# A vision-transformer block on one core: normed rows turned whole and split out of PSUM, router columns beside the gate's, Silu for every unit

## The chip, the core and the metric

The kernel runs on one core of one Trainium2 chip. The metric is the device time of the core in microseconds, the median of several runs. Five engines take part: TensorE (PE, with its weight loads shown as PEld), VectorE (DVE), ScalarE (ACT), GpSimd (POOL) and SyncE (SP), the last for DMA issues only. Each engine works through its own instructions in program order; they wait for each other by semaphores.

## What is computed

The reference is a patch embedding, one attention layer of a linear kind and a mixture of experts. Sixteen images of 3x96x96 give 37 tokens each, 592 in all, of width 192. Cut to what matters:

```python
embeds = einsum('bsp,pd->bsd', patches, W) + b + pos          # 768 -> 192, plus a class token
h  = layernorm(x)                                             # (x - mean) / sqrt(var + 1e-5)
qkv = h @ w_qkv.T                                             # 12 heads of 16
q, k = q / max(sum_tokens|q|, eps), k / max(sum_tokens|k|, eps)
out = q @ (k.T @ v);  x = x + out @ w_proj.T + b_proj
h2 = layernorm(x)
scores = sigmoid(h2 @ router_w.T + router_b)                  # 16 experts in 4 groups
# best 2 groups by the sum of their 2 best, best 4 experts in them, weights normed, times 2.5
h = silu(h2 @ gWg + gbg) * (h2 @ gWu + gbu);  moe = sum_e c_e (h @ gWd + gbd)
shared = (silu(h2 @ sWg + sbg) * (h2 @ sWu + sbu)) @ sWd + sbd
y = x + moe + shared
```

## The kernel before

The 592 tokens lie in five tiles of up to 128 rows (the last has 80). Everything that decides the choice of experts is computed at nearly full precision from a cheaper number format: a value is split into a high half and a low half, and a product of normed rows with weights is the sum of five matmuls (`product`, L432): high and low weights times the high halves, high weights times the low halves, for 128 rows of the width and for the other 64, where high and low halves share one matmul. In `xT` part 0 is the high half of the first 128 columns, part 2 their low half, and part 1 holds the other 64: low halves in partitions 0 to 63, high halves in 64 to 127.

A tile is normed and turned in this way, once before the attention (tiles 0 to 4) and once behind it (tiles 5 to 9 in the numbering of the code). DVE takes sums (`norm`, L1079 to L1099): statistics, variance plus epsilon. POOL raises it to the power -0.5 (`root_of`, L958). DVE makes one Newton step of it, the reciprocal deviation, and writes the normed row to `normed`. ACT copies it into the high half (`high_of`, L745). POOL writes the low half by two subtractions (`low_tok`, L964 and L966). PE turns three pieces of 128 columns (`turn`, L477). ACT takes the three out of PSUM in one pass of 384 columns into `xT` (`take_xT`, L751).

The first half of the program goes: embedding (L457), turns, `kv` and `qk` products, outer products per three images (`outer`), masks on DVE (L1160), `attend` (L544, one small matmul per image, then ACT copies the result to `attn`, L791), `project` (L562). Two warming matmuls stand behind the last `attend` (`keep_warm(2, 5)`).

The second half works in steps. The hidden layer is cut into 14 blocks of up to 128 units (block 1 has 64), the tokens into parts of 256 and 336. A unit is a block and a part: PE makes the gate product and the up product (`gate`, `up`, 10 matmuls). For the first five units ACT makes a sigmoid and DVE multiplies it by the gate (`sigmoid`, `gated`), from unit 5 on ACT makes Silu at once (`silu`). DVE multiplies by the up product (`times_up`). The first five blocks are done for part 0 in steps 0 to 4 and for part 1 in steps 5 to 9. Two products of 16 columns give the router's logits (`router(0)` in step 2, `router(1)` in step 5), their sigmoids are turned in step 6, and DVE and POOL choose experts from there. The weights of the blocks arrive in chunks of two, are split into a high half by ACT and a low half by POOL (L945) or DVE (L1287), eight slots deep. The second halves of the down products run from step 13 on.

The order on each engine is written by hand, step by step. Three things around the change matter. On POOL the low halves of moe blocks 2 to 5 stand ahead of `root_of(5)`. On SP the transfers that lay out masks and projection weights (`lay_out`) stand behind the first three chunks of moe weights. In the first half DVE's part of the weights' low half (`low_xw_1`, L1114) stands ahead of `norm(embedded, new=3, old=2)`.

## Time and profile before

| what | us |
|---|---|
| median of 3 runs | 112.34 (112.27 to 113.39) |
| the profiled execution, whole | 112.28 |
| its span, first to last instruction | 110.5 |
| PE busy | 104.8 |
| DVE busy | 75.8 |
| ACT busy | 54.8 |
| POOL busy | 34.5 |
| moe weights: from issue to landing, median | 4.3 |

The table is read so: the span is shorter than the execution, since the time that starts and ends the program lies around it. Busy time of an engine says how much of the span it had an instruction running. Matmuls overlap, so that a row's length is the time to the end of its last matmul and the cost of one is the distance between two starts.

### The profile page before, as it was taken

How to read it: one execution, taken by the hardware profiler on the slowest of the kernel's cores; microseconds unless marked ns; L12 is line 12 of the kernel's file. 1: busy time of each engine (PE TensorE's matmuls, PEld its weight loads, DVE VectorE, ACT ScalarE, POOL GpSimd, SP SyncE). 2: the span in 40 equal slices, each digit the busy share in tenths (PEclk: the TensorE clock that was granted, in tenths of full speed). 3: DMA queues.
4: the chain of work that ended last, by engine and by line, in shares of the span. 5: the costliest groups of instructions: out<-in, count | busy, mean ns of one | idle time of the engine just before them, and what ended most of it. 6: DMA issues, size and time to landing. Idle time of an engine off the chain costs nothing.

```text
span 110.5 us, 2164 instructions
## 1 busy us (share of the span) xinstructions
PE 104.8 (95%) x709; PEld 95.5 (86%) x709; DVE 75.8 (69%) x238; ACT 54.8 (50%) x127; POOL 34.5 (31%) x70
## 2 busy tenths in 40 slices
PE   6899999999999999989999999999999999999970
PEld 2379979889977977978899999999999999999960
DVE  0047999868707679696382699779998888837650
ACT  0050544994497043466877786548646464413000
POOL 6002697539759856344246200000000000000000
PEclk9999999999999999999999999999999999999998
DMA  2999489970060660000006001878992000000023
GB/s 49 381 397 367 137 253 403 354 297 5 3 193 0 188 194 3 0 0 0 6 0 190 3 0 19 232 236 255 256 273 72 0 0 0 0 0 6 0 71 96
DMA packets 7373, 13.64 MB, mean 123 GB/s; under 512 B 1425, under 2 KB 4146, under 8 KB 7234
## 3 DMA queue, kind: packets, MB, share of 16 engines
q1 hardware_dynamic: 5410, 11.52, 33.4%
q10 hardware_dynamic: 1952, 1.98, 5.4%
q8 instruction: 6, 0.10, 0.4%
q14 instruction: 5, 0.04, 0.1%
HBM read 13.01 MB, written 0.49 MB: 122 GB/s over the span
## 4 chain that ended last, share of the span: by engine, by line
PE 65%; DVE 7%; POOL 7%; DMA 7%; ACT 4%; ACTq 4%; issue 2%; DVEq 0%
PE ps L432 40%; PE ps L660 8%; PE ps L665 7%; DMA xw_raw<-in_x_w 7%; POOL moe_lo L945 4%; PE ps L662 4%; ACTq L344 3%; PE ps L477 2%; PE ps L526 2%; POOL xw_lo L945 1%; ACT v_tok L784 1%; ACTq L353 1%; DVE h_tok L1130 1%; DVE stats L1079 1%; PE ps L528 1%
## 5 line engine op out<-in xcount | busy, mean ns | idle before, releaser
L432 PE MATMUL ps<-xT,moe_hi 128*128 128x256 f32 (+3 forms) x168 | 39.8, 305 | 0.3 <-DVE hid L1231 0.2
L432 PE MATMUL ps<-xT,moe_lo 128*128 128x256 f32 (+3 forms) x112 | 32.5, 298 | 0.0
L432 PEld LDWEIGHTS ps<-xT,moe_hi 128*128 128x128 f32 (+1 forms) x168 | 28.2, 184 | 1.3 <-issue 0.4
L811 ACT ACTIVATE wide<-ps,small_sb 128x336 f32<-128x336 f32 (+2 forms) x23 | 11.8, 515 | 18.1 <-PE ps L432 17.9
L432 PEld LDWEIGHTS ps<-xT,moe_lo 128*128 128x128 f32 (+1 forms) x112 | 20.7, 185 | 0.1
L1231 DVE SCALAR_TENSOR_TENSOR wide<-ps,small_sb,wide 128x256 f32<-128x256 f32 (+1 forms) x18 | 9.3, 518 | 5.9 <-PE ps L432 5.5
L660 PE MATMUL ps<-down_sides,hid_hi 128*128 128x384 f32 (+1 forms) x45 | 13.2, 353 | 0.0
L662 PE MATMUL ps<-down_sides,hid_lo 128*128 128x192 f32 (+1 forms) x45 | 11.3, 251 | 0.0
L945 POOL TENSOR_TENSOR moe_lo<-moe_raw,moe_hi 128x512 fp32r<-128x512 f32 (+1 forms) x8 | 9.5, 1205 | 5.5 <-ACT moe_hi L761 5.5
L457 PE MATMUL ps<-patch_sb 128*128 128x192 f32 (+1 forms) x60 | 10.6, 331 | 0.5 <-DMA patch_sb<-in_patches 0.4
L457 PEld LDWEIGHTS ps<-patch_sb 128*128 128x128 f32 (+1 forms) x60 | 9.4, 182 | 1.7 <-DMA patch_sb<-in_patch_w 0.9
L958 POOL TENSOR_TENSOR root<-root,half_power 128x1 f32<-128x1 f32 (+1 forms) x10 | 5.7, 574 | 11.3 <-DVE root L1091 11.3
L665 PE MATMUL ps<-patch_sb,hid 128*128 128x192 f32 (+3 forms) x50 | 8.6, 326 | 0.0
L761 ACT ACTIVATE moe_hi<-moe_raw 128x512 fp32r<-128x512 f32 (+1 forms) x14 | 8.3, 607 | 0.0
L660 PEld LDWEIGHTS ps<-down_sides,hid_hi 128*128 128x128 f32 (+1 forms) x45 | 8.1, 180 | 0.1
L662 PEld LDWEIGHTS ps<-down_sides,hid_lo 128*128 128x128 f32 (+1 forms) x45 | 8.2, 182 | 0.0
L665 PEld LDWEIGHTS ps<-patch_sb,hid 128*128 128x128 f32 (+3 forms) x50 | 7.9, 182 | 0.1
L1160 DVE TENSOR_TENSOR wide<-ps,blocks 128x384 f32<-128x384 f32 (+3 forms) x12 | 4.5, 416 | 4.9 <-PE ps L528 4.2
L745 ACT ACTIVATE split_tok<-normed 128x192 fp32r<-128x192 f32 (+1 forms) x10 | 3.6, 363 | 8.2 <-DVE normed L1099 8.2
L1264 DVE TENSOR_TENSOR hid_lo<-hid,hid_hi 128x256 fp32r<-128x256 f32 (+1 forms) x18 | 7.5, 457 | 0.0
L834 ACT ACTIVATE hid_hi<-hid 128x256 fp32r<-128x256 f32 (+1 forms) x18 | 7.4, 444 | 0.2
L751 ACT ACTIVATE xT<-ps 128x384 fp32r<-128x384 f32 (+1 forms) x10 | 4.7, 466 | 4.0 <-PE ps L477 4.0
(115 smaller groups left out, 184.7 us busy)
## 6 DMA issues: line engine op xcount, KB each, us to landing
moe_raw<-in_moe_w SPq DMA_DIRECT2D x7, 512.0 KB, 4.3
patch_sb<-in_down_w SPq DMA_DIRECT2D x1, 1344.0 KB, 6.9
patch_sb<-in_patches ACTq DMA_DIRECT2D x5, 192.0 KB, 5.6
patch_sb<-in_patch_w SPq DMA_DIRECT2D x2, 288.0 KB, 4.1
patch_sb<-c_dram SPq DMA_DIRECT2D x2, 222.0 KB, 3.3
xw_hi<-c_dram SPq DMA_DIRECT2D x2, 222.0 KB, 4.9
small_sb<-in_small SPq DMA_DIRECT2D x1, 422.5 KB, 3.4
patch_sb<-in_patches ACTq DMA_DIRECT2D x1, 384.0 KB, 7.6
```

The lines of the kernel that those rows point to most:

```text
L432: last = pe.matmul(o, a, b, start=(i == 0), stop=(i == len(terms) - 1))
L457: last = pe.matmul(ps[0:n, t % 2, 0:D], tile[:, k, :], patch_w[:, k, :], start=(k == 0), stop=(k == PATCH_K - 1))
L660: pe.matmul(o, hid_hi[:, k, a:a + n], down_sides[:, m - SHARED_MB, :], start=False, stop=(m == SPLIT_MB - 1), skip_group_check=True)
L662: last = pe.matmul(o[:, 0:D], hid_lo[:, k, a:a + n], down_sides[:, m - SHARED_MB, 0:D], start=False, stop=False, skip_group_check=True)
L665: last = pe.matmul(o[:, 0:D], hid[0:r, m % BLOCK_SLOTS, a:a + n], down_raw[0:r, m, :], start=(m == 0), stop=(m == MB - 1), skip_group_chec ...
L761: act.activation(moe_hi[:, m % MOE_SLOTS, 0:w], moe_raw[:, c % RAW_SLOTS, a:a + w], ACT.Copy).then_inc(s_moe_hi, 1)
L811: act.activation(prod[0:r, u % T_SLOTS, 0:n], gate_ps(u), ACT.Silu, bias=col("gate_b")[0:r, m:m + 1]).then_inc(s_silu, 1)
L834: act.activation(hid_hi[:, m % HALF_SLOTS, a:a + n], hid[:, m % BLOCK_SLOTS, a:a + n], ACT.Copy).then_inc(s_hid_hi, 1)
L945: pool.tensor_tensor(o, x, hi.bitcast(f32), ALU.subtract).then_inc(done, 1)
L958: pool.tensor_tensor(root[0:n, t, 1:2], root[0:n, t, 0:1], half_power[0:n, :], ALU.pow).then_inc(s_root, 1)
L1231: dve.scalar_tensor_tensor(out=made(u), in0=up_ps(u), scalar=col("up_b")[0:r, m:m + 1], in1=prod[0:r, u % T_SLOTS, 0:n], op0=ALU.add, op1= ...
L1264: dve.tensor_tensor(hid_lo[:, k, a:a + n], hid[:, m % BLOCK_SLOTS, a:a + n], hid_hi[:, k, a:a + n].bitcast(f32), ALU.subtract).then_inc(s_ ...
```

## The change

Norm, turn and split. DVE ends at the Newton step, with a scale and a bias per row (`root` columns 4 and 5). ACT writes the normed row from `h_tok` or `h2_tok` by Identity with that scale and bias (`norm_of`). PE turns the whole row in two pieces of 128 columns (columns 0 to 127 and 64 to 191). ACT takes both out of PSUM in one pass of 256 columns, which makes the high halves (`take_xT`). DVE makes the low halves by subtracting them from PSUM (`low_xT`, two operations per tile, the second over 64 partitions), and the first products of a tile wait for it at their third matmul only.

Router. The 16 router columns are put beside the 64 gate columns of block 1 in `moe_raw`, by chunk 0's own four transfers (`load_first_chunk`), and block 1 comes first in each part (`FIRST_BLOCKS`). Both router products are gone. The score is tanh of half the logit, turned as before and brought to 0.5 + 0.5 t by DVE.

Silu serves every unit; `sigmoid` and `gated` are gone.

Order. On SP `lay_out` stands ahead of the moe weights. On PE turn(2) stands ahead of kv(0), turn(5) ahead of project(2), and the warming matmuls are gone. attend(1,1) writes its first three images to a bank of their own, and ACT copies them apart. On POOL `root_of(5)` stands ahead of the split of block 5.

```diff
@@ the units
+FIRST_BLOCKS = [SHARED_MB - 1] + [m for m in range(EARLY) if m != SHARED_MB - 1]
+UNITS = [(m, j) for j in range(2) for m in FIRST_BLOCKS] + [(m, j) for m in range(EARLY, MB) for j in range(2)]
+XW_COLUMNS = [(D, D + MAIN, TAIL), (D + TAIL, D, MAIN), (2 * D, 2 * D, D), (0, 0, D)]
+XW_SPLITS = [(D, 2 * D), (0, D)]
@@ SP
+            def load_first_chunk():
+                at = 512 * ROUTER_BLOCK
+                up_at, up_n = up_columns(ROUTER_BLOCK)
+                sides = moe_raw[:, 0, at:at + 2 * GATE_AND_ROUTER].rearrange("p (i e) -> p i e", i=2)
+                sp.dma_start(sides[:, :, 0:HALF],
+                             moe_w[:, at:at + 2 * HALF].rearrange("p (i e) -> p i e", i=2)).then_inc(s_moe_in[0], 16)
+                sp.dma_start(sides[:, :, HALF:GATE_AND_ROUTER], x_w[:, :, 3 * D:XW]).then_inc(s_moe_in[0], 16)
...
+            lay_out()
             for c in range(CHUNKS):
@@ PE
             def product(o, hi, lo, x, tokens_are_weights=False, lows=0):
                 for i, (w, part) in enumerate(terms):
+                    if i == 2 and lows:
+                        pe.wait_ge(s_xT_lo, lows)
@@ turn
-                pe.wait_ge(s_tok_hi, t + 1)
-                pe.wait_ge(s_tok_lo, t + 1)
+                pe.wait_ge(s_normed, t + 1)
-                for i in range(3):
+                for i, c in enumerate((0, TAIL)):
@@ gate
                 if u == 0:
                     pe.wait_ge(s_xT, NT + 2)
+                    pe.wait_ge(s_attn_taken, 5)
                 if j == 1:
-                    pe.wait_ge(s_xT, 2 * NT)
+                    pe.wait_ge(s_xT_lo, 2 * NT)
+                if u >= 2 and UNITS[u - 2][0] == ROUTER_BLOCK:
+                    pe.wait_ge(s_scoresT, UNITS[u - 2][1] + 1)
@@ ACT
+            def norm_of(t):
+                n = TILES[t % NT][1]
+                h = h_tok if t < NT else h2_tok
+                act.wait_ge(s_rstd, t + 1)
+                if t >= 3:
+                    act.wait_ge(s_turned, t - 2)
+                act.activation(normed[0:n, t % 3, :], h[0:n, t % NT, :], ACT.Identity, scale=root[0:n, t, 4:5],
+                               bias=root[0:n, t, 5:6]).then_inc(s_normed, 1)
...
+                act.activation(xT[:, 0:2, a:a + n], turned[:, :, 0:n], ACT.Copy).then_inc(s_xT, 1)
@@ the order of ACT around the second turns
-            high_of(7)
-            sigmoid(0)
-            sigmoid(1)
+            norm_of(7)
+            silu(0)
+            scores_of(0)
+            silu(1)
             take_xT(7)
@@ DVE
+            def low_xT(t):
+                a, n = TILES[t % NT]
+                b = turn_bank[t]
+                dve.wait_ge(s_xT, t + 1)
+                dve.tensor_tensor(xT[:, 2, a:a + n], ps[:, b, 0:n], xT[:, 0, a:a + n].bitcast(f32), ALU.subtract)
+                dve.tensor_tensor(xT[0:TAIL, 1, a:a + n], ps[TAIL:128, b, 128:128 + n],
+                                  xT[TAIL:128, 1, a:a + n].bitcast(f32), ALU.subtract).then_inc(s_xT_lo, 1)
@@ the order of DVE
+            norm(embedded, new=3, old=2)
+            low_xT(0)
+            image_columns()
             low_xw_1()
-            norm(embedded, new=3, old=2)
-            image_columns()
-            norm(embedded, new=4, old=3)
+            norm(embedded, new=4, old=3, between=(1, 2))
...
             norm(attended, new=NT + 2)
-            norm(attended, new=NT + 3, old=NT + 2)
-            gated(0)
+            low_xT(NT)
+            norm(attended, new=NT + 3, old=NT + 2, between=(NT + 1,))
             norm(attended, new=NT + 4, old=NT + 3)
             times_up(0)
-            gated(1)
             norm(attended, old=NT + 4)
...
-                if 2 <= step < SILU_FROM:
-                    gated(step)
+                if 2 <= step < NT:
+                    low_xT(NT + step)
```

How the instructions of PE stand from the end of attend(1,1) to the first gate product (L439 is the warming matmul, L562 the projection, L477 the turn, L432 a product), before:

```order
L439 MATMUL ps<-idle 128x512 x2
L562 MATMUL ps<-w_out,attn 128x192 [waits s_h2,s_attn_taken]
L562 MATMUL ps<-w_out,attn 128x192
L477 MATMUL ps<-small_sb,split_tok 128x128 [waits s_tok_lo,s_tok_hi]
L477 MATMUL ps<-small_sb,split_tok 128x128 x2
L562 MATMUL ps<-w_out,attn 128x192 [waits s_h2,s_attn_taken]
L562 MATMUL ps<-w_out,attn 128x192
L477 MATMUL ps<-small_sb,split_tok 128x128 [waits s_tok_lo,s_tok_hi]
L477 MATMUL ps<-small_sb,split_tok 128x128 x2
L562 MATMUL ps<-w_out,attn 80x192 [waits s_h2,s_attn_taken]
L562 MATMUL ps<-w_out,attn 80x192
L432 MATMUL ps<-xT,moe_hi 128x256 [waits s_xT,s_h2,s_moe_lo,s_moe_hi]
```

The same place of PE in the change (L508 is the turn, L599 the projection, L464 a product):

```order
L508 MATMUL ps<-small_sb,normed 128x128 [waits s_normed]
L508 MATMUL ps<-small_sb,normed 128x128
L599 MATMUL ps<-w_out,attn 128x192 [waits s_h2,s_attn_taken]
L599 MATMUL ps<-w_out,attn 128x192
L599 MATMUL ps<-w_out,attn 128x192 [waits s_h2,s_attn_taken]
L599 MATMUL ps<-w_out,attn 128x192
L508 MATMUL ps<-small_sb,normed 128x128 [waits s_normed]
L508 MATMUL ps<-small_sb,normed 128x128
L599 MATMUL ps<-w_out,attn 80x192 [waits s_h2,s_attn_taken]
L599 MATMUL ps<-w_out,attn 80x192
L464 MATMUL ps<-xT,moe_hi 80x256 [waits s_attn_taken,s_xT,s_h2,s_moe_lo,s_moe_hi]
L464 MATMUL ps<-xT,moe_lo 80x256
```

The first turn now leads, the projections of tiles 2 and 3 stand together behind it, a turn has two transposes, and the gate's third matmul, which comes next, waits for `s_xT_lo`.

On DVE, for the tiles behind the attention, before (L1130 adds the projection to the row, L1079 to L1099 are the norm of the new tile and of the one before):

```order
L1130 TENSOR_TENSOR h_tok<-ps,h_tok 128x192 [waits s_hb,s_proj]
L1079 BN_STATS stats<-h_tok 128x6 [waits s_h2]
L1082 TENSOR_SCALAR root<-root 128x1 [waits s_root]
L1085 BN_AGGR mean_var<-stats 128x2 [waits s_dve]
L1088 TENSOR_SCALAR root<-root 128x1 [waits s_dve]
L1091 TENSOR_SCALAR root<-mean_var 128x1 [waits s_dve]
L1094 TENSOR_SCALAR root<-root 128x1 [waits s_dve]
L1099 TENSOR_SCALAR normed<-h_tok,mean_var,root 128x192 [waits s_dve,s_tok_lo]
L1221 SCALAR_TENSOR_TENSOR wide<-ps,small_sb,sig_g 128x256 [waits s_sig,s_gate]
```

And in the change, from the low halves of tile 5 on (L1111 and L1112 are the two subtractions):

```order
L1111 TENSOR_TENSOR xT<-ps,xT 128x128 [waits s_xT]
L1112 TENSOR_TENSOR xT<-ps,xT 64x128
L1143 TENSOR_TENSOR h_tok<-ps,h_tok 128x192 [waits s_hb,s_proj]
L1085 BN_STATS stats<-h_tok 128x6 [waits s_h2]
L1111 TENSOR_TENSOR xT<-ps,xT 128x128 [waits s_xT]
L1112 TENSOR_TENSOR xT<-ps,xT 64x128
L1090 TENSOR_SCALAR root<-root 128x1 [waits s_root]
L1093 BN_AGGR mean_var<-stats 128x2 [waits s_dve]
L1096 TENSOR_SCALAR root<-root 128x1 [waits s_dve]
L1099 TENSOR_SCALAR root<-mean_var 128x1 [waits s_dve]
L1102 TENSOR_SCALAR root<-root 128x1 [waits s_dve]
L1103 TENSOR_SCALAR root<-root,mean_var 128x1
```

The normed row and the gate's multiplication are gone from DVE. The low halves of tiles 5 and 6 stand in front of and inside the norm of tile 8.

## Rows read from the trace of the kernel before

**Rows 1.** The page: busy time, share, instructions; granted clock in 40 slices.

```profile
PE 104.8 (95%) x709; PEld 95.5 (86%) x709; DVE 75.8 (69%) x238; ACT 54.8 (50%) x127; POOL 34.5 (31%) x70
...
PEclk9999999999999999999999999999999999999998
```

**Rows 2.** The chain that ended last, in order of time: start, length, what.

```profile
77.33 1.20 PE ps L432 x10
...
79.91 1.57 PE ps L432 x10
```

**Rows 3.** Timeline of PE, 48 to 57 us: start, length, instructions, idle before.

```profile
52.01 0.32 PE L432 MATMUL ps<-xT,xw_hi 128*16 128x336 f32 x1
...
52.77 0.32 PE L432 MATMUL ps<-xT,moe_hi 128*128 128x336 f32 x1
```

**Rows 4.** Groups of instructions by line and shape: busy us, mean ns, idle before.

```profile
L477 PE MATMUL ps<-small_sb,split_tok 128*128 128x128 f32 x24 | 4.0, 276 | 0.3 <-POOL split_tok L966 0.2
...
L745 ACT ACTIVATE split_tok<-normed 128x192 fp32r<-128x192 f32 x8 | 2.9, 362 | 7.4 <-DVE normed L1099 7.4
...
L811 ACT ACT_TABLE_LOAD x1 | 1.3, 1283 | 0.0
...
L1160 DVE TENSOR_TENSOR wide<-ps,blocks 128x128 f32<-128x128 f32 x1 | 0.3, 292 | 0.2 <-PE ps L528 0.2
```

**Rows 5.** Timeline of PE, 12 to 19 us.

```profile
13.66 2.11 PE L457 MATMUL ps<-patch_sb 128*80 128x192 f32 x12
15.97 0.52 PE L477 MATMUL ps<-small_sb,split_tok 128*128 128x128 f32 x3 [0.20 <-POOL split_tok L966]
16.24 0.42 PE L432 MATMUL ps<-xw_hi,xT 128*112 128x384 f32 x1
...
17.53 0.42 PE L432 MATMUL ps<-xw_hi,xT 128*112 128x384 f32 x1
```

**Rows 6.** Timeline of PE, 36 to 44 us.

```profile
39.48 0.60 PE L439 MATMUL ps<-idle 128*128 128x512 bf16 x2
40.24 0.92 PE L562 MATMUL ps<-w_out,attn 128*128 128x192 f32 x4 [0.16 <-ACT attn L791]
...
43.47 0.36 PE L432 MATMUL ps<-xT,moe_hi 128*128 128x256 f32 x1
```

**Rows 7.** Timeline of DVE, 41 to 44 us.

```profile
41.20 0.36 DVE L1130 TENSOR_TENSOR h_tok<-ps,h_tok 128x192 f32<-128x192 f32 x1 [0.39 <-PE ps L562]
...
42.20 0.15 DVE L1091 TENSOR_SCALAR root<-mean_var 128x1 f32<-128x1 f32 x1
...
43.02 0.27 DVE L1082 TENSOR_SCALAR root<-root 128x1 f32<-128x1 f32 x1
...
43.84 0.38 DVE L1099 TENSOR_SCALAR normed<-h_tok,mean_var,root 128x192 f32<-128x192 f32 x1
```

**Rows 8.** Timeline of ACT, 24 to 52 us.

```profile
24.95 0.64 ACT L761 ACTIVATE moe_hi<-moe_raw 128x512 fp32r<-128x512 f32 x1
...
39.53 0.36 ACT L745 ACTIVATE split_tok<-normed 128x192 fp32r<-128x192 f32 x1 [0.58 <-DVE normed L1099]
...
51.00 0.37 ACT L751 ACTIVATE xT<-ps 128x240 fp32r<-128x240 f32 x1 [0.65 <-PE ps L477]
```

**Rows 9.** Timeline of SP's queue: start, time of the issues, transfers.

```profile
13.58 1.40 SPq L392 DMA_DIRECT2D moe_raw<-in_moe_w  x3
```

**Rows 10.** Timeline of DVE, 12 to 19 us.

```profile
13.67 0.56 DVE L1114 TENSOR_TENSOR xw_lo<-xw_raw,xw_hi 128x400 fp32r<-128x400 f32 x1
14.15 0.35 DVE L1122 TENSOR_TENSOR h_tok<-ps,small_sb 128x192 f32<-128x192 f32 x1
...
15.29 0.21 DVE L1094 TENSOR_SCALAR root<-root 128x1 f32<-128x1 f32 x1
...
15.86 0.43 DVE L1169 TENSOR_REDUCE in_image<-small_sb 128x3 f32<-128x111 f32 x2
```

**Rows 11.** Timeline of POOL, 30 to 40 us.

```profile
32.79 4.97 POOL L945 TENSOR_TENSOR moe_lo<-moe_raw,moe_hi 128x512 fp32r<-128x512 f32 x4 [1.25 <-ACT moe_hi L761]
```

More of the change, by code:

```diff
@@ L682, in _ @@
             turn(1)
+            turn(2)
             kv(0)
-            turn(2)
             kv(1)
@@ L716, in _ @@
                 if step == 2:
-                    router(0)
                     turn(7)
@@ L722, in _ @@
                     turn(9)
-                if step == 5:
-                    router(1)
                 if step == 6:
@@ L815, in scores_of @@
                 a, n = PARTS[j]
-                act.wait_ge(s_logits, j + 1)
-                act.activation(scoresT[:, a:a + n], ps[0:EXPERTS, 7 if j == 0 else 4, 0:n], ACT.Sigmoid,
-                               bias=col("router_b")[0:EXPERTS, :]).then_inc(s_scoresT, 1)
+                u = UNITS.index((ROUTER_BLOCK, j))
+                act.wait_ge(s_gate, u + 1)
+                if j == 0:
+                    act.wait_ge(s_half_b, 1)
+                act.activation(scoresT[:, a:a + n], ps[HALF:GATE_AND_ROUTER, gate_bank(u), 0:n], ACT.Tanh,
+                               bias=half_b[HALF:GATE_AND_ROUTER, :], scale=0.5).then_inc(s_scoresT, 1)
             def high_down(i):
@@ L853, in _ @@
             act.wait_ge(s_idle, 1)
-            act.activation(sig_g[:, 0, 0:1], idle[:, 0:1], ACT.Sigmoid)
+            act.activation(table[:, :], idle[:, 0:1], ACT.Silu)
             def high_xw(i):
@@ L890, in _ @@
             high_down(0)
-            take_attn(1, 0)
-            high_of(5)
-            take_attn(1, 1)
-            high_of(6)
+            act.wait_ge(s_small, 16)
+            act.activation(half_b[HALF:GATE_AND_ROUTER, :], col("router_b")[0:EXPERTS, :], ACT.Copy,
+                           scale=0.5).then_inc(s_half_b, 1)
+            take_attn(1, 0, 6)
+            take_attn(1, 1, 5, (0, FIRST_IMAGES))
+            norm_of(5)
+            take_attn(1, 1, 7, (FIRST_IMAGES, HALF_I))
             take_xT(5)
+            norm_of(6)
             take_xT(6)
-            high_of(7)
-            sigmoid(0)
-            sigmoid(1)
+            norm_of(7)
+            silu(0)
+            scores_of(0)
+            silu(1)
             take_xT(7)
-            high_of(8)
-            sigmoid(2)
-            scores_of(0)
-            high_of(9)
-            take_xT(8)
+            norm_of(8)
+            silu(2)
+            norm_of(9)
             for step in range(STEPS):
-                if 3 <= step < SILU_FROM:
-                    sigmoid(step)
-                if SILU_FROM <= step < NU:
+                if step < NU and UNITS[step] == (ROUTER_BLOCK, 1):
+                    scores_of(1)
+                if 3 <= step < NU:
                     silu(step)
@@ L1067, in link, with norm @@
                 dve.wait_ge(s_dve, mark(ins))
-            def norm(h, new=None, old=None):
+            def norm(h, new=None, old=None, between=()):
                 if new is not None:
@@ L1079, in norm @@
                     a = mark(dve.bn_stats(stats[0:n, new % 2, :], row))
+                for t in between:
+                    low_xT(t)
                 if old is not None:
```

207 lines of the change are left out of this document (87 added, 120 removed).

## Prediction

> **What bounds the kernel now.** I read the page first: TensorE is busy 95% of the span, and its granted clock is full in every slice but the last [rows 1]. A busy PE is not by itself the bound, so I went to the chain that ended last. From about 51 us to the end it is PE work with no wait in it, and two of its pieces give the unit of everything below: ten matmuls of 256 columns take 1.20 us, ten of 336 take 1.57 us [rows 2], so one product (five matmuls) costs 0.60 or 0.78 us. Back there a microsecond is won only by taking matmuls away or by arriving earlier. Before that the chain jumps between DVE, ACT and POOL. I looked there for the places where PE ends a wait, on the timelines: 12 to 18 us (first turns), and 39 to 53 us (second turns, first units). Between 18 and 39 us PE has no wait that the change touches, so a start moved at 18 us moves 39 us alike.
>
> **What is removed from PE.** Both router products: 0.60 and 0.78 us; the second one's rows say the same, 52.01 to 52.77 [rows 3]. One of three transposes in ten turns: three take 0.52 us to the end of the last, one takes 0.276, so one more is (0.52-0.276)/2, some 0.1 each and 1.0 in all [rows 4, 5]. The two warming matmuls, at 39.48, lay in a wait: the projection behind them began 0.16 after them because ACT's copy of attn was late [rows 6]. The router columns beside the 64 gate columns cost nothing, since they widen the stationary side and the moving side stays 256 or 336. Were all of this on the path it would give 2.4 us plus the waits. What decides is when the turned rows and their low halves arrive.
>
> **What is added.** DVE no longer writes the normed row (0.38 us, 43.84 [rows 7]) but one more 1-element operation of 0.1 to 0.2, and, per tile, two subtractions out of PSUM. None is in the trace. The nearest row is a 128x128 product out of PSUM at 292 ns alone [rows 4]; two in a row overlap, so I take 0.45 to 0.47 for the pair. Bounds: 0.35 if they overlap more, 0.6 if they don't at all. Against them stand five multiplications of the gate (about 0.47 each) that Silu takes over, so DVE has the same load in another place. ACT's norm pass takes the place of its copy, same shape, 362 ns [rows 4]; the take of the turned tile shrinks from 384 to 256 columns, and a 240-column one took 0.37 [rows 8], so 0.38. I take the norm with its scale and bias at 0.36, bounds 0.36 and 0.45.
>
> [...]
>
> The chain for one tile is shorter: rstd, ACT 0.36, turn, ACT 0.38, then the first two matmuls of a product may go. POOL's low halves drop out. POOL's xw_lo pieces come 0.8 us or more earlier for the same reason. The second table load goes (1.28 us on ACT [rows 4]); it stands behind the last turn and nothing of PE waited for it, so zero. The tanh instead of sigmoid is the same operation on 16 rows, zero.
>
> **Queues.** On SP the six layout transfers now stand ahead of moe chunk 0, and chunk 0 is four transfers, not one. It was issued at 13.58 [rows 9]; six transfers and four more at some 0.5 us each put its last issue near 18.3 and its landing, with 4 to 5 us, near 23. ACT's first split of it ran at 24.95 [rows 8], so about 2 us of cover remain. If this cover were gone, ACT would stand with copy_q and the k_tail copy behind it. The mask on DVE, which waits for the layout, gains.
>
> **Stretch 12 to 18 us.** Before, PE ran embed(4) from 13.66, turn(1) at 15.97 after a 0.20 wait, kv(0) at 16.24, kv(1) at 17.53 [rows 5]. Now turn(0) is 0.1 shorter, embed(4) ends near 15.7, and turn(1) and turn(2) follow at once (normed(2): rstd near 15.0, ACT to 15.4). But DVE's low half of the weights (0.56), which ended at 14.23, is now behind the norm, low_xT(0) and the two image columns. DVE: h(3) at 13.6 instead of 14.15, the last root step 1.2 later [rows 10], end of rstd 15.0; low_xT(0) to 15.4; image columns (0.43) to 15.8; weights' low half to 16.3. So kv(0) begins at 16.3, kv(1) at 17.2: **0.35 us earlier**. The third matmul of kv(1), at 17.55, needs low_xT(1): h(4), stats, then the pair, to 17.3. Just in time. A pair 0.15 dearer makes it late by little.
>
> **Stretch 39 to 53 us.** PE ends attend(1,1) at 39.13. Before, ACT's pass for normed(5) began at 39.53 [rows 8] because POOL had four moe splits (4.97 us from 32.79) ahead of the root [rows 11]. One split now stands behind the root, so rstd(5) is ready at 38.2 and normed(5) at 39.3, behind the copies of attn. Then: turn(5) 39.35, project(2) 39.55, project(3) 40.2 (ACT's last piece of attn is there at 39.7), turn(6) 40.85, project(4) 41.05, first two matmuls of gate(0) at 41.75, against 43.47 before [rows 6]. The third needs low_xT(6). DVE: h of tile 7 at 40.4, to its variance 1.15 (41.20 to the end of the step at 42.20 [rows 7]), low_xT(5) to 41.95, h and stats of the next 0.75, low_xT(6) to 43.15. So PE waits 1.2 us and goes on at 43.2. The end of gate(0) is at 43.55; with three more products unit 1 ends at 45.3. DVE: rstd(7) at 43.95, rstd(8) at 45.35, times_up(0) to 45.8, rstd(9) at 46.6. ACT: norm(7) to 44.35, silu(0), scores, silu(1) to 45.55. gate(2) needs the scores taken (45.15), and turn(7) stands at 45.3: no wait. Units 2, 3, 4 with a turn before each end at 49.45.
> gate(5) needs the low half of all ten tiles. ACT takes tile 8 behind silu(3), then splits moe block 6, silu(4), and takes tile 9 to 49.87; before, it took it at 51.00 [rows 8]. low_xT(9) ends at 50.3, gate(5) starts at **50.35**, a wait of 0.9. Before it started at 52.77 [rows 3]. That is 2.42 us, of which 0.35 is from the first stretch.
>
> Behind it the order of PE is the old one, the expert choice begins earlier by 3 us because DVE no longer stands behind the table load, and nothing adds or takes. **Sum:** 2.4 us. The profiled execution took 112.28 us, 1.78 around its span of 110.5; the median of the runs is 112.34. 112.28-2.4 is **109.9 us**.
>
> **Rivals.** (A) The forecast, 109.9 us. (B) Low halves decide: the DVE pair costs 0.6 and ACT's norm 0.45. Five pairs up to gate(5) make 0.15 each, three norms 0.09 each, and the first stretch gives its 0.3 back: +1.3, so 111.2. For: both waits I find are DVE's. Against: the row of 292 ns. (C) The waits close: if DVE reaches low_xT(6) and (9) sooner than my queue says, the 2.1 us of waits go in part; half of it gives 108.8, two thirds 108.5. (D) Slower: the clock. The warming matmuls are gone and a wait of 1.2 us, two transposes apart from it, stands right behind. If the granted clock fell there to 1.2 GHz, each of the ten products of units 0 to 4 would cost 0.60 more, +6.0 less the 0.9 wait that it would hide: 112.28-2.4+5.1 = 115.0. It decides from the point where four products run slow. The Trainium skill (TensorE: Matmul & The Clock Gate, Part 4) says that transposes do not count as PE-busy, which speaks for it. Against it: before, six transposes and two waits lay between 39.48 and 43.47 [rows 6] and the clock stayed full [rows 1]. (E) Chunk 0 lands late: by over 2 us, each further microsecond is one on ACT; a landing at 28 would make 112.3, no change. (F) That the change does not do what it says: if tanh needed a table of its own, four more loads would stand in ACT's queue; the program listing of the change has one load in all, so I give it nothing.
>
> **Chances.** A 0.60, B 0.17, C 0.13, D 0.05, E 0.05. The range reaches from C to B: 108.5 to 111.4. About 1% is what can be told from no change. Faster by over 1% (below 111.2): A, C and under half of B, 0.80. Within 1%: the rest of B and most of E, 0.13. Slower: D and what of E lands later still, 0.07.
>
> **What would show it.** Only one ACT_TABLE_LOAD; kv(1) near 17.2; gate(0)'s third matmul near 43.2 with a wait named for DVE's subtraction; gate(5) near 50.35 behind such a wait; from there PE without idle time. A pair above 0.55 us is B. PEclk below 9 in the slices at 40 to 50 us is D. ACT's first moe split waiting for a DMA is E. I would be wrong if kv(0) waits for the low weights past 16.7, or if PE waits for s_scoresT.

## The result and the profile after

The changed kernel takes 111.8 us (median of 20 runs, 111.39 to 112.84), the kernel before beside it 112.67 (20 runs, 112.27 to 114.0). The ratio is 0.9913, 95% interval 0.9888 to 0.9938: 0.9 us faster, where 2.4 were forecast and 111.4 was the upper end of the range. The profiled execution took 111.75 us with a span of 109.7, so 2.05 lie around it (1.78 before).

In 36 of 109 executions of the kernel before and 5 of 20 of the changed one the granted clock lies at 0.50 for over 3 us somewhere between 39 and 45 us and the time is about 1.0 us longer, so times below are medians of the executions with a mean clock of 0.99 or more ("at full clock"). That gives 111.71 for the changed kernel (15 executions) and 112.49 to 112.63 for the kernel before in the five series beside the experiments (10 to 19 executions each). Where the dip lies is read from the six profiled executions that have it.

The page of the changed kernel, busy time and granted clock:

```profile
PE 102.7 (94%) x687; PEld 93.8 (86%) x687; DVE 77.1 (70%) x253; ACT 54.5 (50%) x128; POOL 26.5 (24%) x50
...
PEclk9999999999999999999999999999999999999999
```

PE has 22 matmuls and 2.1 us less to do than in [rows 1], and the time does not follow. The operations that the trace of before did not have, in groups by line and shape (busy us, mean ns, idle before):

```profile
L773 ACT ACTIVATE normed<-h_tok,root 128x192 f32<-128x192 f32 x8 | 4.3, 542 | 6.7 <-DVE root L1103 6.7
...
L1112 DVE TENSOR_TENSOR xT<-ps,xT 64x128 fp32r<-64x128 f32 x8 | 2.3, 294 | 0.1
L1111 DVE TENSOR_TENSOR xT<-ps,xT 128x128 fp32r<-128x128 f32 x8 | 2.3, 282 | 0.8 <-ACT xT L780 0.8
...
L878 ACT ACT_TABLE_LOAD x1 | 1.3, 1283 | 6.5 <-issue 6.5
```

ACT's norm pass measures 0.54 us, and DVE's two subtractions do not overlap: 0.58 for the pair. There is one table load left. The first stretch on DVE and POOL:

```profile
15.09 0.28 DVE L1111 TENSOR_TENSOR xT<-ps,xT 128x128 fp32r<-128x128 f32 x1
15.38 0.29 DVE L1112 TENSOR_TENSOR xT<-ps,xT 64x128 fp32r<-64x128 f32 x1
...
16.07 0.92 DVE L1127 TENSOR_TENSOR xw_lo<-xw_raw,xw_hi 128x384 fp32r<-128x384 f32 x1
```

```profile
15.42 1.14 POOL L971 TENSOR_TENSOR xw_lo<-xw_raw,xw_hi 128x192 fp32r<-128x192 f32 x2
```

and PE's timeline where it ends a wait:

```profile
17.24 0.40 PE L464 MATMUL ps<-xw_hi,xT 128*112 128x384 f32 x1 [1.00 <-DVE xw_lo L1127]
...
24.63 0.88 PE L561 MATMUL ps<-v_tok,hid 112*128 112x384 f32 x2 [0.17 <-DVE wide L1173]
...
37.56 3.03 PE L582 MATMUL ps<-wide 128*128 128x37 f32 x32
...
40.79 0.44 PE L508 MATMUL ps<-small_sb,normed 128*128 128x128 f32 x2 [0.20 <-ACT normed L773]
...
43.38 0.32 PE L464 MATMUL ps<-xT,moe_hi 128*80 128x256 f32 x1
...
44.92 0.46 PE L464 MATMUL ps<-xT,moe_hi 128*80 128x256 f32 x2 [1.10 <-DVE xT L1112]
...
47.12 0.38 PE L508 MATMUL ps<-small_sb,normed 128*128 128x128 f32 x2
47.48 0.36 PE L464 MATMUL ps<-xT,moe_hi 128*128 128x256 f32 x1
...
52.58 0.35 PE L464 MATMUL ps<-xT,moe_hi 128*80 128x336 f32 x1 [0.89 <-POOL moe_lo L971]
...
102.01 5.04 PE L695 MATMUL ps<-patch_sb,hid 128*128 128x192 f32 x30
```

with, at the same places, PE in the kernel before:

```profile
23.89 0.81 PE L526 MATMUL ps<-v_tok,hid 112*128 112x384 f32 x2
...
36.52 3.03 PE L544 MATMUL ps<-wide 128*128 128x37 f32 x32
...
102.08 5.04 PE L665 MATMUL ps<-patch_sb,hid 128*128 128x192 f32 x30
```

and DVE's second subtraction for tile 9 in the changed kernel:

```profile
52.08 0.24 DVE L1112 TENSOR_TENSOR xT<-ps,xT 64x80 fp32r<-64x80 f32 x1
```

kv(0) starts at 17.24 against 16.24 [rows 5]; outer(1) at 24.63 against 23.89; the second half's attend at 37.56 against 36.52. So the first stretch is 1.04 us late. Then gate(0) starts at 43.38 against 43.47 [rows 6], but its third matmul waits until 44.92, where the kernel before issued it at 43.79: the delay is still 1.13 us there. It is won back behind that, and at the end of unit 4, at 51.5, PE is some 0.5 us ahead of the old kernel, which stood there at 52.01. The wait ahead of gate(5) takes that again: gate(5) starts at 52.58 against 52.77 [rows 3]. (The releaser named in that row is not the one that gate(5) needs: it is the split of block 6, and gate(5) waits for the low halves of all ten tiles, the last of which ended at 52.32.) The last down products stand 0.07 us apart, 102.01 and 102.08. **From gate(5) on TensorE is ahead of the old kernel by 0.19 us at most, and by 0.07 at the end.** The difference in span comes behind its last matmul. The transfers of the last stretch, before (first fence) and after (second), with the row of each queue's packets and the last output's landing:

```profile
GB/s 0 0 0 154 284 343 319 319 319 354 319 307 308 327 177 248 178 83 0 0 0 0 12 24 24 0 0 0 0 0 0 0 0 0 0 0 0 0 0 0
...
q1 hardware_dynamic: 368, 0.26, 33.5%
q14 instruction: 1, 0.01, 1.4%
...
out_tokens<-h_tok SPq DMA_DIRECT2D x1, 60.0 KB, 2.5
```

```profile
GB/s 0 0 49 162 275 356 323 307 323 323 323 340 340 323 307 292 243 178 178 227 226 194 130 17 0 0 0 0 0 0 0 0 0 0 0 0 0 0 0 0
...
q1 hardware_dynamic: 368, 0.26, 45.8%
...
out_tokens<-h_tok SPq DMA_DIRECT2D x1, 60.0 KB, 1.8
```

In the kernel before one 8 KB packet of the instruction queue falls into the last output transfer. The transfer rate goes to zero, and a few packets come alone behind it (12, 24, 24 GB/s): in the list of packets, five of 768 B, one after another, the first right when the 8 KB packet, which took 0.6 us, has ended. That they waited behind it on one DMA engine is my reading; the list has the times and not the engine. The transfer lands after 2.5 us. In the changed kernel no such packet is there and it lands after 1.8.

### The profile page after: what moved, and what is told of

It reads as the page before. It is cut to its first block, busy times and chain, and to the rows that moved or that the text cites. A ratio compares the mean times of both kernels' runs of the same rounds, so it can differ in the third digit from the quotient of the medians.

```text
span 109.7 us, 2099 instructions
## 1 busy us (share of the span) xinstructions
PE 102.7 (94%) x687; PEld 93.8 (86%) x687; DVE 77.1 (70%) x253; ACT 54.5 (50%) x128; POOL 26.5 (24%) x50
## 4 chain that ended last, share of the span: by engine, by line
PE 81%; DVE 10%; ACT 3%; issue 2%; POOL 2%; ACTq 0%
PE ps L464 37%; PE ps L690 8%; PE ps L489 8%; PE ps L695 7%; PE ps L582 5%; PE ps L471 4%; PE ps L692 4%; PE ps L561 3%; PE ps L599 2%; DVE xT L1112 2%; PE ps L563 1%; DVE stats L1085 1%; POOL moe_lo L971 1%; DVE xT L1111 1%; ACT normed L773 1%
## 5 line engine op out<-in xcount | busy, mean ns | idle before, releaser
L464 PE MATMUL ps<-xT,moe_hi 128*128 128x256 f32 (+5 forms) x168 | 39.7, 305 | 2.0 <-DVE xT L1112 1.1
L464 PE MATMUL ps<-xT,moe_lo 128*128 128x256 f32 (+5 forms) x112 | 32.5, 298 | 0.0
L464 PEld LDWEIGHTS ps<-xT,moe_hi 128*128 128x128 f32 (+2 forms) x168 | 28.2, 185 | 3.2 <-issue 1.6
L832 ACT ACTIVATE wide<-ps,small_sb 128x256 f32<-128x256 f32 (+3 forms) x28 | 14.2, 507 | 19.3 <-PE ps L464 19.0
L464 PEld LDWEIGHTS ps<-xT,moe_lo 128*128 128x128 f32 (+2 forms) x112 | 20.8, 185 | 0.0
L773 ACT ACTIVATE normed<-h_tok,root 128x192 f32<-128x192 f32 (+1 forms) x10 | 5.4, 542 | 7.3 <-DVE root L1103 7.3
L464 PE MATMUL ps<-xw_hi,xT 128*112 128x384 f32 (+1 forms) x18 | 5.5, 362 | 1.0 <-DVE xw_lo L1127 1.0
```

Source lines behind the costliest of these rows:

```text
L464: last = pe.matmul(o, a, b, start=(i == 0), stop=(i == len(terms) - 1))
L773: act.activation(normed[0:n, t % 3, :], h[0:n, t % NT, :], ACT.Identity, scale=root[0:n, t, 4:5], bias=root[0:n, t, 5:6]).then_inc(s_norme ...
L832: act.activation(prod[0:r, u % T_SLOTS, 0:n], gate_ps(u), ACT.Silu, bias=col("gate_b")[0:r, m:m + 1]).then_inc(s_silu, 1)
```

## The experiments

**Series 1: the order in the changed kernel.** The first moves `low_xw_1()` ahead of `norm(embedded, new=3, old=2)` on DVE.

```diff
+            low_xw_1()
             norm(embedded, new=3, old=2)
             low_xT(0)
             image_columns()
-            low_xw_1()
```

> The changed kernel with DVE's part of the weights' low half ahead of the norm of tiles 3 and 2 again, as in the kernel before. Theory (a late start is carried on): kv(0) begins near 16.3 instead of 17.24 us, PE is 0.8 to 0.9 us earlier at 18 us and, if nothing between absorbs it, gate(5) at 51.7 to 52.0 instead of 52.58 and the time 0.6 to 0.9 us shorter than that of the change. Rival (DVE is full from 16 to 24 us in any order): kv(0) is earlier but kv(1) or kv(3) waits for low halves, and the time stays within 0.2 us of the change.

111.39 us at full clock (2 executions; the median of all four is 111.84, ratio 0.9895, 0.9831 to 0.996). kv(0) starts at 16.59, 0.65 earlier, but turn(5) at 40.49, only 0.3 earlier. So kv(0) moves nearly as the theory has it, and the time by 0.3 us, between theory and rival.

> The changed kernel with two moves: low_xT(6) directly behind low_xT(5), and ACT's split of moe block 6 behind take_xT(9). Theory (DVE's and ACT's queues set the two waits of PE): gate(0) goes on at 44.2 instead of 44.92 us, gate(5) begins at 52.0 instead of 52.58, the time is 0.5 to 0.7 us shorter than that of the change. Rival (the chain of the norms from the projection of the last tiles sets gate(5)): gate(0) is earlier but gate(5) stays at 52.5 and so does the time.

Its edit puts `low_xT(6)` directly behind `low_xT(5)` and splits block 6 a step later (`SPLIT_AT = {4: 6, 5: 7}`). 111.58 at full clock (4 executions), 0.13 less than the changed kernel, which is the rival's outcome. Its profiled execution was one with the low clock from 40 to 44 us, so the wait at gate(0) can't be read from it; ahead of gate(2) a wait of 0.61 us for ACT's pass over the scores (L841) has appeared, and the one of 0.89 ahead of gate(5) is still there.

> Both orders of the two kernels above together. If each wait is set by its own place in a queue the gains add: 1.1 to 1.5 us below the change, near 110.4 us. If both only move one and the same chain, the sum is no more than the larger one, 0.6 to 0.9 us.

Both edits. 111.27 (3 executions), 0.44 us less than the changed kernel and short of both outcomes. At full clock gate(0)'s third matmul waits 0.45 instead of 1.10, gate(2) 0.61 for the scores, gate(5) 0.89 as before. Its rows showed what holds the first stretch when the weights' half is early:

```profile
16.34 0.40 PE L464 MATMUL ps<-xw_hi,xT 128*112 128x384 f32 x1
...
24.07 0.88 PE L561 MATMUL ps<-v_tok,hid 112*128 112x384 f32 x2 [0.17 <-DVE wide L1173]
```

kv(0) is within 0.1 us of the kernel before and outer(1) 0.18 late. It waits for DVE's mask(0), behind which now stands the pair for tile 3 (0.6 us, 22.48 to 23.1).

> The kernel before with the six layout transfers ahead of the moe weights on SP and nothing else. Theory (the mask on DVE waited 0.70 us for the layout, off PE's path): time within 0.2 us of the kernel before. Rival (part of the 0.87 us that the change wins comes from this queue, by the mask or by how the last transfers fall): 0.4 to 0.9 us shorter than the kernel before.

The kernel before with `lay_out()` ahead of the loop over chunks on SP. 112.3 at full clock (7 executions) against 112.62 beside it: 0.3 us, between the two outcomes. The ratio to the kernel before, 0.9966 (0.9922 to 1.0009), is not clear of one.

**Series 2: the terms of the sum.** First the norm pass back on DVE:

```diff
-                    dve.tensor_scalar(root[0:k, old, 5:6], root[0:k, old, 3:4], g, mean_var[0:k, old, 0:1],
-                                      ALU.mult, ALU.mult).then_inc(s_rstd, 1)
+                    dve.tensor_scalar(normed[0:k, old % 3, :], hrow, mean_var[0:k, old, 0:1], root[0:k, old, 4:5],
+                                      ALU.subtract, ALU.mult).then_inc(s_normed, 1)
```

> The changed kernel with the norm pass put back on DVE (a subtract and a multiply, 0.38 us each in the kernel before) in place of DVE's fifth root column (0.27) and ACT's Identity (0.53 to 0.55). Everything else as changed. Theory (ACT's Identity, 0.17 to 0.19 longer than the forecast and one engine further down the chain, is part of what the first stretch lost): each turn can start 0.3 to 0.5 us earlier, turn(5) starts at 40.1 to 40.5 instead of 40.8, and in executions at full clock the time is 111.0 to 111.4 against 111.65 of the changed kernel. Rival (DVE is the engine in short supply at 14 to 18 and at 43 to 47 us, the 0.11 more on it per tile is paid and ACT's pass is cover): 111.6 to 112.0.

112.4 at full clock (5 executions), 0.7 us slower. My theory fell. The granted clock of its profiled execution was 0.75, so the same kernel ran once more:

> The same kernel as e5_norm_on_dve, which was 0.75 us slower than the changed kernel where 0.3 to 0.6 us less was expected, and whose profiled execution had a clock of 0.747 all through: for a profile at full clock. Theory: the norm pass on DVE (0.38 to 0.4 each, some over 0.6 where POOL works on SBUF at the same time, as 1.23 at 17.66 us in the kernel before) lengthens DVE's own chain by 0.15 to 0.8 per tile, so that turn(3), mask(0) and outer(1) come later than in the changed kernel, and attend ends at 40.9 to 41.3 instead of 40.5. Rival: up to attend nothing is later, and the loss lies behind 41 us, at gate(0) and gate(5).

112.26 (5 executions).

```profile
24.09 0.60 PE L464 MATMUL ps<-xw_hi,xT 128*112 128x384 f32 x2 [0.26 <-DVE xT L1112]
25.04 0.88 PE L561 MATMUL ps<-v_tok,hid 112*128 112x384 f32 x2 [0.17 <-DVE wide L1173]
...
53.17 0.35 PE L464 MATMUL ps<-xT,moe_hi 128*80 128x336 f32 x1 [0.89 <-DVE xT L1112]
```

outer(1) is 0.4 us later than in the changed kernel. By turn(5) only 0.14 of it is left (40.93); at gate(5), behind the two DVE waits, it is 0.59. The rival's mechanism was the right one, and its size, up to 112.0, was too small: ACT's pass is long but cheap, DVE is what is short.

> The changed kernel with the two router products of the kernel before issued again ahead of turn(7) and of gate(5), on 16 columns of the q, k, v weights; their results are not used, so only TensorE's work is added (five matmuls of 256 columns, five of 336). Theory (the removed products were worth something only where nothing waits): the first pushes turn(7) by 0.6 us, the second stands behind the same wait as gate(5) and costs its 0.78 us whole; so 0.8 to 1.4 us more, 112.4 to 113.0 at full clock, which says that the router's removal alone is worth what the whole change gained. Rival (both lie in waits that stay): less than 0.3 us more.

The two products were issued again ahead of turn(7) and gate(5), their results unused. 112.59 at full clock (7 executions), 0.9 us more; the second stands behind the wait:

```profile
53.08 0.33 PE L464 MATMUL ps<-xT,xw_hi 128*16 128x336 f32 x1 [0.69 <-DVE xT L1121]
```

So the forecast's term for the router is real: put back into the changed kernel, its 1.38 us cost 0.9.

> The changed kernel with the two warming matmuls (128x512 of bf16) that it dropped ahead of turn(5) put back, into a bank that is free there. Theory on the clock (the dip at 42 to 44 us comes by chance in about a quarter to a half of the executions, with these matmuls or without: it fell in the kernel before too, which has them): executions at .98 stay between a fifth and a half, and the time at full clock is 0 to 0.3 us above 111.65. Rival (the dropped matmuls kept TensorE at 2.4 GHz): no execution at .98 is left, and the median falls by 0.2 to 0.4 us.

The edit is `keep_warm(2, 4)` ahead of `turn(5)`. Five of 12 executions have the lower clock, 111.89 at full clock in the other seven. The profiled one shows the dip, with PE at work all through it:

```profile
40.00:41.00 1.00, 1.00 (x17) 0.97 (x16) 0.29 (x2) 0.89 (x3) 0.70 (x2) 0.94 0.21 82
41.00:42.00 1.00, 1.00 (x5) 0.49 (x4) 0.56 (x4) 0.47 (x2) 0.00 (x0) 0.50 0.73 111
42.00:43.00 1.00, 1.00 (x6) 1.00 (x5) 0.00 (x0) 0.46 (x2) 0.00 (x0) 0.50 0.93 373
43.00:44.00 1.00, 1.00 (x5) 1.00 (x4) 0.17 (x1) 0.36 (x1) 0.00 (x0) 0.50 0.11 41
44.00:45.00 1.00, 1.00 (x8) 0.96 (x7) 0.90 (x5) 0.00 (x0) 0.00 (x0) 0.85 0.00 0
```

(stretch and its length, busy time with instructions of PE, PEld, DVE, ACT and POOL, granted clock, DMA share, GB/s). The level there is 1.2 GHz. The clock falls just before 41 us, at the end of the 32 small matmuls of attend (128x37, from 38.04 to 41.1), and is back at 2.4 GHz between 44 and 45 us; turn(5) and the projections lie in between. The warming matmuls start at 41.05, when it has fallen already, so they are not its cause, and they don't prevent it. Why it falls in some executions and not in others stays open.

> The changed kernel with the chain to gate(5) shortened: turn(9) between gate(3) and up(3) instead of ahead of gate(4); ACT takes xT(8) ahead of silu(3) and xT(9) right behind it, and splits weight block 6 a step later; DVE makes both low halves ahead of times_up(3). The same instructions, another order. Theory (the wait of 0.9 us at gate(5) is ACT's queue ahead of xT(9), and TensorE is the bound from there on): gate(5) starts at 51.4 to 51.8 instead of 52.6, all that follows comes earlier by as much, 110.7 to 111.0 at full clock. Rival (what follows waits for DVE or for the router's chain at 54 us instead): gate(5) is early, but turn_scores stays at 54.3 and the time at 111.4 to 111.8.

```diff
                     gate(step)
+                    if step == 3:
+                        turn(9)
                     up(step)
```

on PE; on ACT `take_xT(8)` ahead of silu(3) and `take_xT(9)` behind it; on DVE `low_xT(9)` behind `low_xT(8)`; and the late split of block 6. 110.42 us at full clock (3 executions), 1.3 us less than the changed kernel and below what the theory gave; ratio to the kernel before 0.9782 (0.972 to 0.9844). The row of gate(5), now without a wait:

```profile
51.63 0.31 PE L464 MATMUL ps<-xT,moe_hi 128*80 128x336 f32 x1
```

and the last down products start at 101.00 instead of 102.01. The wait at gate(5) held a microsecond of the change's gain, and nothing behind it takes that back. Several places were moved at once; of them the late split of block 6 was also in e2 and e3, where it left the wait as it was. The others were not tried one by one.

**Series 3: is that the order or the change?**

> The order of e9_turn9_early together with that of e1_low_weights_first (DVE makes the weights' low half ahead of the third tile's norm). Theory (the two act in different stretches and add): e1 brought turn(5) forward by 0.3 us, so 110.1 us at full clock against 110.42 of e9. Rival (behind 41 us the chain over DVE decides, and an earlier TensorE only waits longer for the low half at gate(0)): 110.3 to 110.5.

One execution at full clock, 110.2; three at the lower clock, 111.16.

> As e10_turn9_and_weights, and DVE makes low_xT(6) directly behind low_xT(5), ahead of the norm of tile 8. Theory (the wait at gate(0) gets 0.4 us shorter, but what it delays, tile 7's and 8's norms, makes turn(7) and gate(2) wait by as much): the same as e10 within 0.2 us. Rival (since gate(5) no longer waits, what is gained at gate(0) stays): 0.3 to 0.4 us less than e10.

Two at full clock, 110.02 and 110.6; two at the lower, 111.06; ratio 0.9781 (0.972 to 0.9841). Both are at or a little under e9, and too few executions are at full clock to tell 0.2 us.

> The kernel before with the order of e9 as far as it has it: turn(9) between gate(3) and up(3), weight block 6 split a step later (ACT already takes xT(8) and xT(9) early there). Theory (in the kernel before nothing waits at router(1) and gate(5), since its second router product and longer turns fill that time): within 0.2 us of the kernel before at full clock, 112.4 to 112.7; so the 1.2 us that e9 gained belong to the change. Rival (the order itself is what is worth 1 us, whatever the kernel): 111.3 to 111.7.

113.5 at full clock (6 executions): 0.9 us **slower** than before, neither of my two outcomes.

```profile
50.84 0.40 PE L477 MATMUL ps<-small_sb,split_tok 80*128 80x80 f32 x3 [0.71 <-POOL split_tok L966]
```

The old chain to a turn (DVE, ACT's copy, POOL's low halves) is too long for the earlier place, so the gain of e9 is not one of the order alone.

**Series 4: the end of the program.** All ten profiles of the changed code near full clock that I had by then show the last output landing after 1.8 us (e5 at a clock of 0.75: 1.6), the three with the old code (before, e4, e12) after 2.5, 2.8 and 2.9. DVE's instruction list is 328 long before and 331 after, SP's 70 and 73. In e13 (DVE 338) the 8 KB packet came another 2.6 us earlier relative to the end, while SP's list was as in the changed kernel: so I took it for DVE's.

```diff
             dve.memset(idle[:, :], 0.0).then_inc(s_idle, 1)
+            dve.memset(root[:, 0, 3:4], 0.0)
+            dve.memset(root[:, 2, 3:4], 0.0)
+            dve.memset(root[:, 4, 3:4], 0.0)
```

> The kernel before with three memsets of 128x1 on DVE behind its first instruction, at 1 us, where DVE is idle until 6.6 us; DVE's list is then 331 instructions long, as in the changed kernel (328 before). Theory (the 8 KB packet in front of the last output's is the fetch of DVE's instructions, and comes when DVE gets to a fixed place in its list, which three instructions more put earlier): that packet leaves the last transfer alone, which lands after 1.8 us instead of 2.5 to 2.9, and the time at full clock is 111.7 to 111.9 instead of 112.6, with nothing else of the change made. Rival (it is SP's fetch, or the landing hangs on where the tiles lie in SBUF, which the change moved): 2.5 to 2.9 and 112.6 as before.

The packet moves from 0.76 us ahead of the last packet's end to 2.67 ahead, out of the transfer, which lands after 1.8:

```profile
out_tokens<-h_tok SPq DMA_DIRECT2D x1, 60.0 KB, 1.8
```

The time does not show it: the ratio to the kernel before is 1.0002 (0.9962 to 1.0041), with seven of ten executions at the lower clock. At full clock there are three, 111.78, 112.19 and 112.98 (112.53 beside them); at the lower clock the median is 112.89 against 113.53. The profiled one, the slowest of the three, shows another wait. DVE's first mask waited 2.5 us for the layout transfers, 0.7 in the profile of before, and PE behind it:

```profile
25.15 0.88 PE L526 MATMUL ps<-v_tok,hid 112*128 112x384 f32 x2 [1.34 <-DVE wide L1160]
```

> The kernel before with three more instructions in SP's list (six waits for semaphores, two to an instruction, that are over when the queue gets there), 73 as in the changed kernel. Theory (the packet is DVE's): landing 2.5 to 2.9 us and 112.4 to 112.8 at full clock, as before. Rival (it is SP's): landing 1.8 us and 111.7 to 111.9.

112.92 at full clock (8 executions), 0.4 us slower than the kernel before beside it and a little above the theory's 112.8, with the packet still there and a landing of 2.6. (The mask waited 1.54 us for the layout in its profile.)

```profile
q14 instruction: 1, 0.01, 1.6%
...
out_tokens<-h_tok SPq DMA_DIRECT2D x1, 60.0 KB, 2.6
```

> The changed kernel with 125 waits for an own semaphore, long met, behind DVE's first instruction (21 to 50 ns each, over at 4 to 7 us, DVE's next work is at 6.6 us): 456 instructions, the place of 328 in a row of 128 to a packet. Theory (DVE's fetch): the packet comes back in front of the last transfer, which lands after 2.5 to 2.9 us, and the time at full clock is 112.3 to 112.7, so that nearly nothing is left of the gain. Rival: landing 1.8 us, 111.6 to 111.9.

The packet and the landing of 2.6 us came back in the changed kernel. The time says nothing: the list was too long at its start, the first embedding waited 5.0 us for DVE, and the median is 119.76.

```profile
q14 instruction: 1, 0.01, 1.4%
...
out_tokens<-h_tok SPq DMA_DIRECT2D x1, 60.0 KB, 2.6
```

> The kernel before with both side effects of the change and nothing of its purpose: the layout transfers ahead of the weight chunks (as in e4) and DVE's list three instructions longer (as in e14). Theory (these two are the whole gain; what the removed matmuls give in the second stretch, the first stretch takes): landing of the last output 1.8 us, no wait for the layout, 111.4 to 111.8 at full clock, the time of the changed kernel. Rival (they are worth half, the rest comes from the change's own work): 112.0 to 112.3.

**111.64 us at full clock (9 executions, eight of them 111.46 to 111.85) against 112.49 beside it**; ratio 0.9928 (0.9892 to 0.9964). The kernel before with these two alone is as fast as the changed kernel (0.9913). Its profile has the mask without a wait, and the short landing:

```profile
22.14 0.82 DVE L1160 TENSOR_TENSOR wide<-ps,blocks 128x384 f32<-128x384 f32 x2
```

```profile
36.81 3.03 PE L544 MATMUL ps<-wide 128*128 128x37 f32 x32
...
102.38 5.04 PE L665 MATMUL ps<-patch_sb,hid 128*128 128x192 f32 x30
```

```profile
out_tokens<-h_tok SPq DMA_DIRECT2D x1, 60.0 KB, 1.8
```

> The changed kernel with the layout transfers behind the first weight chunks again. SP issues them only at about 18.5 us, since chunk 0 takes four issues now, and they land at 24 to 26 us, where mask(0) wants them at 23.1. Theory (DVE's first mask and with it outer(1) wait for them): outer(1) 1 to 2.5 us later than 24.6, 112.5 to 114 at full clock, with more spread; so the move was needed for the change and is not a gain by itself. Rival (the transfers are early enough): 111.6 to 111.9.

112.26 at full clock (3 executions, 111.95 to 112.43). That is 0.55 us more than the changed kernel, on few executions, in between the theory's 112.5 and the rival's 111.9. Of outer(1)'s wait 0.48 us is the layout:

```profile
24.28 0.82 DVE L1173 TENSOR_TENSOR wide<-ps,blocks 128x384 f32<-128x384 f32 x2 [0.48 <-DMA w_out<-in_small]
...
25.25 0.88 PE L561 MATMUL ps<-v_tok,hid 112*128 112x384 f32 x2 [0.62 <-DVE wide L1173]
```

## Where the prediction failed

**Stretch 12 to 18 us.** This is the step that failed. kv(0) was to start at 16.3 and kv(1) at 17.2, together 0.35 us earlier; they started at 17.24 and 18.18, 0.65 us later. kv(0) waited for the low weights past 16.7, which the prediction names as a sign of being wrong. The 0.94 us between 16.3 and 17.24 come off DVE's rows. The root steps ended at 15.17 and not 15.0. The pair measured 0.58 to 0.60, the upper bound (0.45 to 0.47 taken), and ended at 15.67 and not 15.4; the subtraction row of 292 ns did not shrink in a row of two. The weights' low half took 0.92 instead of 0.56 and ended at 16.99. And kv(0) started 0.25 behind that end, for which the sum had nothing. (The norm on ACT was mis-sized too, 0.54 against bounds of 0.36 to 0.45: the same shape as the copy is not the same cost when a scale and a bias per row come in. It did not hold kv(0): turn(1) and turn(2) were done by 16.3.)

The low half of the weights started at 16.07, when POOL was on its own piece of the same weights, from 15.42 to 16.56. In e1 both engines were on them from 13.7 on:

```profile
13.70 0.55 DVE L1127 TENSOR_TENSOR xw_lo<-xw_raw,xw_hi 128x384 fp32r<-128x384 f32 x1
```

```profile
13.71 1.40 POOL L971 TENSOR_TENSOR xw_lo<-xw_raw,xw_hi 128x384 fp32r<-128x384 f32 x1
```

There DVE kept its 0.55 and POOL took 1.40, where it took 1.00 in the changed kernel with DVE elsewhere. So in these rows the one that starts second pays. In the kernel before DVE's 0.56 [rows 10] stands beside this row, and I read only the first:

```profile
13.62 1.51 POOL L945 TENSOR_TENSOR xw_lo<-xw_raw,xw_hi 128x400 fp32r<-128x400 f32 x1
```

There POOL's row begins 0.05 us ahead of DVE's, and still it is POOL that pays.

The Trainium skill (SBUF — State Buffer, "SBUF: two separate sides") says that a DVE operation with two SBUF inputs and a GpSimd operation that reads SBUF take a shared pair of ports by an exclusive lock, so that the later one is blocked until the first ends. The rows of the changed kernel and of e1 agree with it. The two of the kernel before do not, if their starts are taken as they stand; they lie 0.05 us apart, and times on POOL are rough.

**"Between 18 and 39 us PE has no wait that the change touches."** That was wrong too. The pair for tile 3 stands ahead of mask(0) on DVE; outer(1) slips from 0.30 (kv(3)) to 0.74 us late, and the second attends are 1.04 late. e3 has kv(0) nearly on time: outer(1) is still 0.18 late, and turn(5), at 40.24, is 0.55 better than in the changed kernel where 1.44 were missing. In the forecast attend(1,1) ended at 39.13; it ended near 40.5, and turn(5) started at 40.79 and not 39.35. That is 1.4 of the 2.2 us by which gate(5) missed its forecast (52.58 against 50.35).

**Stretch 39 to 53 us.** Relative to its start this went nearly as written, but 0.8 us slower. The two waits were forecast at 1.2 and 0.9 and are 1.10 and 0.89. From the start of turn(5) to gate(5) I had 11.0 us; it took 11.79. PE's rows place the 0.8: 0.4 is there when turn(7) starts, at 47.12. Another 0.2 comes at gate(2), which starts 0.36 behind turn(7), where gate(3) starts 0.14 behind turn(8). gate(2) needs the scores, and ACT's pass over them ended at 47.23, so I read it as a wait for them, the other sign of being wrong; in e2 and e3 that wait is named, 0.61 us. The last 0.15 lies between the last product of unit 4 and gate(5). For the first 0.4, ACT's longer pass and the pair, 0.18 and 0.13 a time, are my explanation; no run shows it. That the router's products count was right (e6: 0.9 of 1.38).

**Behind it.** "Nothing adds or takes" was wrong at the very end. The landing of the last output is 0.7 us shorter, and three instructions in DVE's list decide it (e14, e15, e16). What that is worth in time no run measured cleanly; by the difference of e17 and e4 it is about 0.5 us. The layout's place on SP is worth 0.3 (e4), and in the changed kernel 0.55 (e18, three executions). e17 has both and reaches the time of the changed kernel. I had written that the mask "gains" by the layout and given it no number, although its wait of 0.70 us stood in the trace.

That wait varies in the old code. It is 0.70, 1.21, 1.54 and 2.52 us in the profiles of before, e12, e15 and e14, and the second attends start at 36.52, 36.76, 37.01 and 37.85. With the layout ahead there is no wait, and they start at 36.84 (e4) and 36.81 (e17). So the profile of before, 112.28 us where the median at full clock is 112.49 to 112.63, is the one with the shortest wait, and I take this for the reason that the two profiles are only 0.5 us apart.

So what norm, turn, split, router and Silu do together came to about zero in time, to within 0.2 us. Against e17, which has the same landing and the same layout, the changed kernel starts the second attends 0.75 us later (37.56 against 36.81) and the last down products 0.37 earlier (102.01 against 102.38), and 0.25 us more lie around its span. As far as e17 shows it, the gain of 0.9 is the layout's place and the length of DVE's list, two things that the forecast put at nothing.

**The rivals.** B (low halves decide, 111.2) named the right place, with the pair at its bound; its sum had only 0.3 for the first stretch where 1.4 were due. C did not come. D did not come as written: the clock dips in some executions, between 39 and 45 us and not for all of units 0 to 4, costs 1.0 us, and does so before as after (36 of 109 and 5 of 20 executions); in e7 it falls ahead of the warming matmuls. E is out: the first split of weights waited for no DMA. F is out: one table load.

**What stays open.** The time around the span is 1.75 to 1.93 us in kernels with the old code and 1.85 to 2.35 with the new; by the medians, 1.8 and 2.0 to 2.05, some 0.2 to 0.25 is lost. In the latter another 8 KB instruction packet comes 2.5 to 2.8 us behind the last output, in the former none; whether it is the cause was not tried. Nor was a layout of PSUM tried in which outer(1) needn't wait for mask(0).

## What to carry to other kernels

Before you book a gain to the matmuls removed, compare the start of the last matmul in both profiles and what lies behind it: here TensorE's last products moved by 0.07 us between two executions that lie 0.5 apart. Read the operation on the other engine at the same moment beside every DVE duration, and count a new operation with a scale and bias per row as new, not as a copy. When a chain is made shorter, its places in the order have to be moved earlier as well, or the gain stays in a wait (e9: 1.3 us). And before you credit a gain to what a change is for, put its other effects alone into the old kernel (e17).

## What the chip showed that I had not expected

- Instruction packets of 8 KB fall among the packets of the data. With one in it, a last transfer of 60 KB lands 0.7 to 1.1 us later (2.5, 2.8, 2.9, 2.6 and 2.6 us with it, in five profiles; 1.8 without it, in thirteen). Three instructions more in DVE's list moved it by 1.9 us. The Trainium skill (Runtime: NRT & Kernel Launch, "Instruction fetch mechanics") says that an engine's sequencer fetches the next block of its list by a DMA queue of its own while it works, and calls the cost mostly hidden; the traces show such packets all through the work, 16 KB in queue 8 and 8 KB in queue 14, and whether each engine has its own queue they don't tell. In the last transfer of before, e4, e12, e15 and e16 the cost was not hidden.
- The norm by scale and bias per row, 128x192 out of SBUF: 0.54 us on ACT, where a copy of that shape takes 0.36 [rows 4].
- Two subtractions out of PSUM in a row, 128x128 and 64x128: 0.29 us each, no overlap.
- The granted clock fell to 0.50 just before 41 us in the profile of e7, at the end of 3 us of matmuls of 37 columns, and rose again between 44 and 45 us, with PE busy 1.00 of the time all through. The profiles of e1, e2, e4, e10 and e11 show the same near there. Such executions are 1.0 us longer.
